# Attention on one core: the issue order of maxima, scores, values and turns taken from a table, with ScalarE following it

## The diff under test

The list of a group is written out as a table of letters: m a maximum, a digit a score of that head, v the values of the next step, c a cut, t a turn. It has the same counts per group as before (160 m, 160 digits, 40 v, 4 c, 4 t), but between two v there are now two to eight m and two to eight digits, so that scores can be a step and more ahead of the values. The units of a query block come in the order of a second table, in which narrow (diagonal) and 512-wide units are mixed, and neighbours are no longer always of different halves of TensorE's rows. ScalarE walks the same list: an exponential where the second score of a pair stands, the copy of a finished block where its last values stand. The lead stays 80 units, and the number of ring banks and of buffers stays.

```diff
-LEAD = 20
+LEAD = 80
...
+ORDER = (
+    "mm103m2mv m0m1mm23mmv 1mmm0v m23mm10mt230mm1v "
+    "3m2mv m10mc2m3mmm10mv mm23mv mm1023mmv "
+    "mm103m2t0m1m32mv m103mmv 1mm2m0mm23mv 0m21m3mv "
+    "mm01v m2m31mm0v m23mmv mm012m3t01mmv "
+    "2m3mm0v m123mmv 1mm0m23v mm01m32mv "
+    "0mm1mc3mm2v mm01mm3m2mm1mv 0m3mm2v mm102m3c01m2m3v "
+    "m01mv m2m3mm1v 0mm3m2v m0m1m23tm0m1v "
+    "3m2m1mm0v mm23m10mv mm32m0mmm123mmv mm01m3v "
+    "cm2m0v 1m2mm3v mm10m23v mm01m32mmm10mv "
+    "m32m0mv m123mmv m012mm3v m0m123v"
+).replace(" ", "")
+UNITS = [[(int(u[0], 16), int(u[1]), int(u[2])) for u in text.split()] for text in (
+    "010 130 120 300 330 000 210 020 100 030 320 200 310 110 220 230",
...
+)]
...
+    for n in range(GROUPS):
+        heads, value = [0] * GH, n * len(STEPS) - 1
+        cuts = iter([(n, QB - 2), (n, QB - 1), (n + 1, 0), (n + 1, 1)])
+        turns = iter([(n - 1, QB - 1)] + [(n, i) for i in range(QB - 1)])
+        for what in ORDER:
+            if what == "m":
+                out += [event for event in (next(units, None),) if event]
...
+            elif what == "v":
+                out += [("values", value, None)] if value >= 0 else []
+                value += 1
             else:
...
+                h = int(what)
+                s = heads[h]
+                if s == max(heads) and s:
+                    out += beside(n, s - 1)
+                out.append(("scores", n * len(STEPS) + s, h))
+                heads[h] += 1
...
-            for k in range(GROUPS * len(STEPS)):
-                n, s = divmod(k, len(STEPS))
-                i, j = STEPS[s]
+            def exponential(k, p):
+                i, j = STEPS[k % len(STEPS)]
...
+            scored = set()
+            for what, k, arg, _, _, _ in SCHEDULE[FIRST_STEP:]:
+                if what == "scores":
+                    if (k, arg // 2) in scored:
+                        exponential(k, arg // 2)
+                    scored.add((k, arg // 2))
+                if what == "values" and k + 1 < GROUPS * len(STEPS):
+                    n, s = divmod(k, len(STEPS))
+                    i, j = STEPS[s]
+                    if j == NT * (i + 1) - 1:
+                        copy_out(n, i)
             copy_out(GROUPS - 1, QB - 1)
```

More of the change, by code:

```diff
@@ L3 @@
 from contextlib import ExitStack
-from itertools import permutations
+from itertools import zip_longest
 F32 = mybir.dt.float32
@@ L128 @@
 STEPS = [(i, j) for i in range(QB) for j in range(NT * (i + 1))]
-LEAD = 20
+LEAD = 80
+PREPARE_STEP = 22
 RING = 3
@@ L136 @@
 CUTS = 2 * GH
-QUAD = 4
-LAST_TURN = 3
-MASK_COST = 100
 FLAG_STEP = 20
@@ L150, in max_width @@
     return P * (t % NT + 1) if c == t // NT else TB
[L153 to L164, removed]
-            else:
[L166 to L175, removed]
-    out = []
-    for k in range(0, 2 * steps, 2):
-        units = [unit for lane in lanes for unit in lane[k:k + 2]]
-        out.append(list(min(filter(alternate, permutations(units)), key=cost)))
-    return out
@@ L184 @@
[L184 to L200, removed]
@@ new lines, with alternate, maxima, attention_schedule @@
+UNITS = [[(int(u[0], 16), int(u[1]), int(u[2])) for u in text.split()] for text in (
[8 rows of a table added]
+)]
+def alternate(units):
+    lanes = [[unit for unit in units if unit[1] % 2 == e] for e in range(2)]
+    return [unit for pair in zip_longest(*lanes) for unit in pair if unit]
+def maxima():
+    for n in range(GROUPS):
+        for i in range(QB):
+            for k, unit in enumerate(UNITS[i]):
+                yield ("max", n, unit) + ((i,) if k == len(UNITS[i]) - 1 else ())
+def attention_schedule():
+    units, out, lead = maxima(), [], []
+    lead = [next(units) for _ in range(LEAD)]
+    for i in range(QB):
+        own = [event for event in lead if event[2][0] // NT == i]
+        lane = alternate([event[2] for event in own])
+        events = [("max", 0, unit) for unit in lane]
+        if own and len(own) == len(UNITS[i]):
+            events[-1] += (i,)
+        if out and events:
+            events.insert(1, ("cut", 0, i - 1))
+        out += events
+    for n in range(GROUPS):
+        heads, value = [0] * GH, n * len(STEPS) - 1
[4 more added lines that the diff above has]
+                out += [event for event in (next(units, None),) if event]
+            elif what == "c":
+                g, i = next(cuts)
+                out += [("cut", g, i)] if g < GROUPS else []
+            elif what == "t":
+                g, i = next(turns)
+                out += [("turn", g, i)] if g >= 0 else []
+            elif what == "v":
+                out += [("values", value, None)] if value >= 0 else []
+                value += 1
+            else:
+                h = int(what)
[4 more added lines that the diff above has]
+                heads[h] += 1
+    return out + beside(GROUPS - 1, len(STEPS) - 1) + [("values", GROUPS * len(STEPS) - 1, None), ("turn", GROUPS - 1, QB - 1)]
@@ new lines, in beside @@
+def beside(n, s):
+    out = []
+    if s == KEYS_STEP and 0 < n < GROUPS - 1:
+        out.append(("load", n + 1, 0))
+    if s == QUERIES_STEP and n + 1 < GROUPS:
+        out.append(("load", n + 1, 1))
+    if n == GROUPS - 2 and s == FLAG_STEP:
+        out.append(("flag", 0, None))
+    if n == GROUPS - 1 and s == PREPARE_STEP:
+        out.append(("prepare", 0, None))
+    if n == GROUPS - 1 and s >= len(STEPS) - DC - 1 and s < len(STEPS) - 1:
+        out.append(("turn_x", s - len(STEPS) + DC + 1, None))
+    return out
@@ L255, with unit_start @@
 LAST_RINGED = SCHEDULE[-1][3]
-EARLY = {3: (0, 4), 4: (4, 8), 5: (8, 12), 6: (12, 16), 7: (16, LEAD)}
+EARLY = {3: (0, 16), 4: (16, 32), 5: (32, 48), 6: (48, 64), 7: (64, LEAD)}
 SEGMENTS = 2 * DC + 2
-def quad_start(q):
+def unit_start(n):
     seen = 0
     for k, event in enumerate(SCHEDULE):
-        if seen == QUAD * q:
+        if seen == n:
             return k
         seen += event[0] == "max"
-FIRST_STEP = quad_start(LEAD)
+FIRST_STEP = unit_start(LEAD)
 def early_events(g, segment):
@@ L277, in early_events @@
         return []
-    first, last = (quad_start(q) for q in EARLY[g])
+    first, last = (unit_start(n) for n in EARLY[g])
     count = last - first
@@ L849, in copy_out @@
                 nc.scalar.activation(o_t[:, :], ps_o[:, :], ACT.Copy).then_inc(o_copied, 1)
-            for k in range(GROUPS * len(STEPS)):
-                n, s = divmod(k, len(STEPS))
-                i, j = STEPS[s]
+            def exponential(k, p):
+                i, j = STEPS[k % len(STEPS)]
                 skip = max(0, (j - NT * i) * P)
-                if k == 0:
+                if k == 0 and p == 0:
                     act.wait_ge(env["first_placed"][QB - 1], 16 * FIRST_ROWS)
[L857 to L865, removed]
+                for e in range(2):
+                    act.wait_ge(scores_ps[e], 2 * k + p + 1)
+                if p == 0 and k >= P_SLOTS:
+                    act.wait_ge(pv_done, k - P_SLOTS + 1)
+                nc.scalar.activation(probs[k % P_SLOTS][:, 2 * p:2 * p + 2, skip:TB], ps_s[p][:, :, skip:TB],
+                                     ACT.Exp).then_inc(exp_done, 1)
+            scored = set()
[9 more added lines that the diff above has]
+                        copy_out(n, i)
             copy_out(GROUPS - 1, QB - 1)
```

## The program it belongs to

```python
# x: (2, 2048, 256), 16 heads of 16, float32 throughout
kqv = layernorm(x) @ W_kqv
score = einsum('bqhd,bkhd->bhqk', q, k) / sqrt(256) + m[h] * (k_pos - q_pos)
attn = softmax(where(causal, score, -inf))
x = x + layernorm(einsum('bhqk,bkhd->bqhd', attn, v))
h = silu(xn @ w1 * s1) * (xn @ w2 * s2)          # xn = layernorm(x)
h = gelu(h @ h1 * s); h = gelu(h @ h2 * s)       # 256 -> 1024 -> 1024 -> 1024
x = x + layernorm(h @ w3 * s3)
```

## The kernel as it stood

| what | value |
|---|---|
| time, median of 3 runs | 1611.05 us (1610.78 to 1612.9) |
| profiled execution: its time, its span | 1611.67 us, 1609.9 us |
| mean granted TensorE clock | 0.991 |
| busy share of the span: TensorE, VectorE, ScalarE, GpSimd | 97%, 67%, 54%, 25% |
| attention units, exponentials, value matmuls | 1280 reductions, 640 activations, 2560 records |

### Profiler output for the unedited kernel

The page is one execution under the profiler, slowest core; times in us unless marked ns, Lnnn a source line. Parts: engine busy times, 40 slices in busy tenths (PEclk is TensorE's granted clock), DMA queues, the critical chain, the costliest instruction groups (busy, mean ns, idle before and its releaser), DMA issues.

```text
span 1609.9 us, 26353 instructions
## 1 busy us (share of the span) xinstructions
PE 1556.9 (97%) x9888; PEld 1029.4 (64%) x9888; DVE 1083.8 (67%) x2167; ACT 877.0 (54%) x1155; POOL 396.0 (25%) x261
## 2 busy tenths in 40 slices
PE   6999999999999999999999969999999999999997
PEld 5765555454554545545454458888888878888886
DVE  6779898898988989889898164343444344444442
ACT  4436666766667666676667734443344643433332
POOL 2131835809459090300322040000000000000000
PEclk9999999999999999999999989999999999999999
DMA  6428135071350702306310131112111563222221
GB/s 174 117 86 130 51 52 103 15 126 41 50 94 26 126 16 49 53 2 100 106 41 28 39 105 56 76 78 78 78 65 52 188 194 128 78 78 78 78 78 40
DMA packets 65505, 126.94 MB, mean 79 GB/s; under 512 B 8224, under 2 KB 49056, under 8 KB 59184
## 3 DMA queue, kind: packets, MB, share of 16 engines
q1 hardware_dynamic: 58352, 99.68, 24.6%
q0 software_dynamic: 7056, 25.96, 5.2%
HBM read 69.24 MB, written 30.75 MB: 62 GB/s over the span
## 4 chain that ended last, share of the span: by engine, by line
issue 45%; PE 44%; POOL 2%; DVE 2%; DMA 1%; SPq 0%; POOLq 0%; ACT 0%; ACTq 0%
PE ring L294 16%; PE att_ps_o L937 15%; PE att_ps_s L913 8%; PE att_ps_s L916 1%; DVE part_max L314 1%; PE ring L297 1%; PE ring L923 1%; POOL fin_h1l L1220 1%; DMA raw<-in_h 1%; PE qkv_ps_kq L648 1%; POOL wide L1117 1%; PE qkv_ps_v L662 1%; PE ring L306 0%; DMA raw<-in_w 0%; POOL wide L1113 0%
## 5 line engine op out<-in xcount | busy, mean ns | idle before, releaser
L314 DVE TENSOR_REDUCE part_max<-ring 128x1 f32<-128x512 f32 (+3 forms) x1280 | 695.3, 602 | 75.3 <-PE ring L297 51.6
L862 ACT ACTIVATE att_probs<-att_ps_s 128x1024 f32<-128x1024 f32 (+3 forms) x640 | 544.1, 895 | 241.2 <-PE att_ps_s L913 121.4
L294 PE MATMUL ring<-att_ks,att_qs 56*128 56x512 f32 (+3 forms) x640 | 221.1, 444 | 0.3
L294 PE MATMUL ring<-wide 56*128 56x512 f32 (+3 forms) x640 | 215.4, 444 | 2.5 <-DMA wide<-kq_early 1.0
L1059 PE MATMUL fin_ps<-fin_hh,h1h 128*128 128x512 f32 x512 | 201.5, 393 | 10.7 <-ACT fin_ho L1267 10.7
L1059 PE MATMUL fin_ps<-fin_hl,h1h 128*128 128x512 f32 x512 | 200.1, 391 | 0.0
L1059 PE MATMUL fout_ps<-ah,wide 128*128 128x512 f32 x512 | 199.3, 389 | 0.0
L1059 PE MATMUL fout_ps<-al,wide 128*128 128x512 f32 x512 | 198.4, 388 | 0.0
L294 PEld LDWEIGHTS ring<-att_ks,att_qs 56*128 56x128 f32 x640 | 93.2, 183 | 145.6 <-DVE part_max L314 126.5
L294 PEld LDWEIGHTS ring<-wide 56*128 56x128 f32 x640 | 91.3, 183 | 139.1 <-DVE part_max L314 101.3
L913 PE MATMUL att_ps_s<-att_qs,att_ks 58*128 58x512 f32 (+3 forms) x640 | 157.1, 400 | 3.8 <-ACT att_probs L862 2.7
(11 more groups left out here) (147 smaller groups left out, 2366.9 us busy)
## 6 DMA issues: line engine op xcount, KB each, us to landing
h<-fin_ho SPq DMA_DIRECT2D x16, 1024.0 KB, 3.9
att<-h SPq DMA_DIRECT2D x8, 2048.0 KB, 8.9
raw<-in_h POOLq DMA_DIRECT2D x16, 512.0 KB, 4.6
raw<-in_h2w SPq DMA_DIRECT2D x16, 512.0 KB, 3.9
raw<-in_w POOLq DMA_DIRECT2D x10, 512.0 KB, 4.3
xs<-in_x SPq DMA_DIRECT2D x9, 512.0 KB, 4.6
vs<-qkv_vt POOLq DMA_DIRECT2D x8, 544.0 KB, 4.1
att_ks<-xo_xn SPq DMA_DIRECT2D x32, 128.0 KB
```

Of the source, the lines that this page charges most:

```text
L294: last = nc.tensor.matmul(bank[:, 0:w], env["qs"][n % 2][p][rows, t * P:(t + 1) * P], env["ks"][n % 2][p][rows, c * TB:c * TB + w], start= ...
L314: nc.vector.reduce_max(part_max[:, h, t, c:c + 1], env["ring"][at % RING][:, 0:max_width(t, c)], axis=AX.X).then_inc(env["ring_used"], 1)
L862: nc.scalar.activation(probs[k % P_SLOTS][:, 2 * p:2 * p + 2, skip:TB], ps_s[p][:, :, skip:TB], ACT.Exp).then_inc(exp_done, 1)
```

## A guess before measuring

The prediction took VectorE as nearest to a limit in steady attention, VectorE and TensorE pacing each other. About half of VectorE's roughly 70 us of idle time, 35 us, would go, giving 1577 us, between 1555 and 1606.

## Timing with the edit

Change in run time: -1.7%.

The changed kernel takes 1584.24 us (median of 4 runs, 1582.27 to 1585.04) where the kernel before, run beside it, takes 1611.19: ratio 0.9829, interval 0.9813 to 0.9844, so 27 us less. The profiled execution's span is 1582.2 us, and the mean granted clock is 0.991 as before.

A forecast was written before the change was run, and what follows sets the result against it.

The forecast's parts named there:

- faster: Sign for the whole kernel: 1577 us, between 1555 and 1606; chances faster 0.80, within 0.2% 0.07, slower 0.13.
- Why the ring runs dry: Full-width attention steps: values hold TensorE 1.06 us, three ring banks run dry, VectorE idles about 0.2 us; narrow units lose more.
- More maxima just ahead of the values: In attention steps, the change puts more maxima just ahead of the value matmuls; no separate size given.
- mixes widths so that wide reductions cover them: In attention, narrow units mixed with wide ones are covered by wide reductions during the values; no separate size given.
- Scores run ahead, so that values wait less for an exponential: In attention, the change lets scores run ahead, so values wait less for an exponential; no separate size given.
- The size: Attention, 115 to 860 us: VectorE idles 9.4% of 745 us, about 70 us; about half, 35 us, should go.
- mean step of about 2.3 us: Attention step on TensorE: values, four scores and four maxima must fit into about 2.3 us.
- Maxima of one row half: TensorE in attention: maxima of the same row half can no longer run side by side; no separate size given.
- TensorE gets little slack: TensorE in attention: little slack, as values, four scores and four maxima must fit into each mean step.
- The tail: From 860 us on, few maxima are left and VectorE is busy 25.77 of 60 us; this stays as it is.

## Review

### Why the prediction was right, and where it was off

The prediction said faster, 1577 us in a range of 1555 to 1606; 1584.24 us was measured.

**Main cause, shown.** For each maximum TensorE fills one of three PSUM banks (the ring) and VectorE reduces it; VectorE idles when it has reduced all three while TensorE is on a block of value matmuls. That idle time falls from 75.3 to 48.9 us, and these 26.4 us are nearly all of the 27 us of the result. In both kernels and five reorderings of the same work at nearly the same granted clock, whose spans differ by up to 76 us, the span less this idle time is the same within 3.1 us. The idle time falls because the three maxima ahead of a full-length block of values (1.06 us) are now nearly always 512 wide: before, 9 of the 28 such blocks of a group had a narrower one among the three, and these cost 25.6 us of idle time in 600 us; now 3 have, and they cost 5.3. With 12 narrow and wide maxima per group exchanged in the changed kernel, so that it is 9 of 28 again, and with the order of issue, the row halves and the widths of each stretch kept, the kernel took 1608.61 us: 24 of the 27 us gone.

**Why the ring runs dry.** The prediction had this right: three banks hold at most three units, the values hold TensorE for 1.06 us, and a 128-wide reduction (0.28 us) covers little of it where a 512-wide one (0.68 us) covers more. It is the three together that count. The kernel before had a narrow unit directly ahead of the values in three of the 40 steps of a group; these waited 0.47 to 0.97 us, the others 0.159. Spreading just those 16 units in the old issue order, one of each width per step with the widest last, left a narrower one among the three ahead of 9 full-length blocks, as before, and took 1605.16 us, 6 us less than the kernel before.

**"More maxima just ahead of the values".** This step of the prediction was wrong. The table has fewer: one maximum directly ahead of each block of values before, 29 for 40 blocks in the table, 19 of which have a score there. What counts is how wide the units in the ring are. With the new mixed unit order in the old issue order the last unit was narrow at 79 of 226 blocks, and the kernel took 1660.35 us, 3% more than before. So the prediction's "mixes widths so that wide reductions cover them" holds only with an order of issue that puts the wide ones ahead of the long values; mixing by itself was harmful.

**"Scores run ahead, so that values wait less for an exponential".** This step was half right, and not enough. The waits from 200 to 800 us, changed kernel (engine, line waited for: us in total, times, longest):

```profile
PEld ring L305 <- DVE part_max L325: 132.5, 235, 1.2
...
PEld att_ps_s L932 <- ACT att_probs L871: 43.8, 70, 0.8
...
PEld att_ps_o L956 <- ACT att_probs L871: 6.8, 26, 0.4
```

and the kernel before:

```profile
PEld ring L294 <- DVE part_max L314: 187.8, 354, 0.8
...
PEld att_ps_o L937 <- ACT att_probs L862: 16.5, 64, 0.4
```

Values wait 6.8 us for exponentials where they waited 16.5, but scores, for which the kernel before shows no such wait, now wait 43.8 us for them. The kernel with the narrow units moved last has the same scores ahead of values, 42.0 us of that wait, and hardly any gain.

**The size.** The prediction took half of about 70 us of VectorE's idle time, 35 us. It was 26.4 of 75.3, a third. No row gave the half; that the size came near it is luck. Its mean step of about 2.3 us was also too short: by the period of a group a step took 2.52 us before and 2.42 after (100.7 and 96.6 us for 40). What stays is mostly idle time that a ring of three 512-wide units leaves at full-length values: 0.152 us at each of 155 in 600 us (0.177 at 113 before); with three banks no order tried here removed it.

**Maxima of one row half.** The prediction said that maxima of one row half of TensorE can no longer run side by side, and that TensorE gets little slack. Neighbours in one half, maxima and scores together, rose from 112 to 429 pairs of some 2100. Two 512-wide maxima of one half start 0.336 us apart in the changed kernel, two in different halves 0.003 in the kernel before (medians). With the new table and the widths in their old order, putting the halves where the changed kernel has them made the kernel 2.2% faster, part of which may be the granted clock; in the old issue order with mixed widths, keeping pairs in different halves made it 0.7% faster. So the cost is there; what it takes in the changed kernel was not measured by itself.

**The tail.** The prediction let it stay. From the last block maximum to the first matmul of the feed-forward part it is 42.2 us before (875.1 to 917.3) and 44.4 after (846.7 to 891.1), and the group period before the last group is 99.4 us where the others are 96.6 (100.7 before). Some 5 us of the gain are given back there. Within that longer period, from 750 to 760 us, the granted clock was 0.83 and one wait of VectorE 1.34 us long; the rest of the cause stays open.

**What stays open.** In the old issue order wide units put last gave 6 us, and 9 with the work of the steps evened as well; the other 18 or so came only with this table and this unit order together. Whether an old-style order with a full-width ring ahead of nearly all long values would reach them was not tried, and why a full-width ring leaves 0.152 us in the changed kernel and 0.217 in the evened one was not separated (stretches with two to eight maxima, scores ahead, or both). Either half of the change alone was 3 to 5% slower than the kernel before. With the table alone 18 of the 28 full-length values have a narrower unit in the ring, and part comes at a lower granted clock (0.973). With the maxima at fixed places among the scores (1710.69 us) it is only 8 of 28, with 41.7 of 112.2 us of idle time in 600 us: most of that loss is not explained by the widths in the ring.

### What to carry to other kernels

Where an engine feeds a short ring and also has long blocks of other work, ask what the consumer still has queued when a block begins: fill the whole ring, not only its last place, with the longest pieces ahead of the longest blocks, and put short pieces ahead of short blocks. Read the idle time of the consumer by its place in the order of issue, not only by its sum. A table of issue and the order of the pieces that fill it are one object; half of it is not half of the gain, and here it was a loss.

### What the runs showed of the hardware that was not expected

Two neighbouring 512-wide maxima on different halves of TensorE's rows start 0.003 us apart in the kernel before (median), in one half 0.336 us in the changed kernel; there the median for different halves is 0.029 us. The Trainium skill, page "TensorE: Matmul & The Clock Gate", section "Why this matters for your kernels", says that matmuls with few rows run side by side when their slices lie in different row groups, with starts at most 4 ns apart (it states this for slices of 32 rows; here the halves are 64). The trace of the kernel before agrees with 0.003 us.

Six reorderings of the same work ran from 1651 to 1711 us, a spread larger than the change's gain. The mean granted clock was lower in all of them, 0.961 to 0.988 where the kernel before has 0.991: with the maxima put back at fixed places and the rest of the change kept it was 0.961, and in one stretch

```profile
700.00:800.00 100.00, 98.29 (x641) 47.97 (x640) 76.87 (x153) 60.92 (x70) 12.88 (x4) 0.90 0.22 32
```

it was 0.90, a mean of its full level of 2.4 GHz and spells at 1.2, where the kernel before has 1.00. TensorE waited there for banks and for exponentials (117.1 and 54.5 us from 200 to 800 us). So a part of what an unlucky order costs may come through the clock. The span less the idle time in front of the reductions is 1542.0 to 1550.2 us in the four reorderings at a clock of 0.961 to 0.980, and 1531.9 to 1535.0 us in all other kernels: the difference, 7 to 18 us, is what a lower clock can have cost outside that idle time. How much of the idle time itself comes of the clock was not separated.
